# Decayed sums of the context in four blocks of time, with a reordered first stretch of loads

## What was changed

A second copy of the context, `ctxC`, is laid out on the host as four blocks of 32 time steps, each block with its 16 sequences one after the other. It is loaded into `rT` and squared in place; `dec` gets a buffer of its own. A block of 512 columns is scanned at once for block 0 and in halves of 256 for the others, after the last sum of the block before has been multiplied by the decay and added to the first column. Block 0 is scanned in the fill, the half blocks in steps 2, 3, 7, 10, 11 and 15, with the squares of blocks 1 to 3 at steps -7, -2 and 1. The statistics of tiles 0 to 2 are taken at once, the splitting of the bias rows moves to step -1. The loads get a new order: the first four tiles of `x` and the packed weights `wpk` stand first in SyncE's queue, `cols` and block 0 of `ctxC` in ScalarE's, and the context itself (1 MB) and `gate_w` come later and are waited for in step 6.

```diff
@@ build
-        dec = cw2[:, 0:G4, :].rearrange("p b t -> p (b t)")
+        rC = rT[:].rearrange("p b t -> p (b t)").rearrange("p (c b t) -> p c b t", c=NG, b=B)
+        dec = sb("dec", [P, 512])
@@ block.sync
             xv = a["x"].rearrange("(i p) d -> p i d", p=P)
+            sp.dma_start(x[:, 0:4, :], xv[:, 0:4, :]).then_inc(ld_x[0], 16)
+            sp.dma_start(wpk[:], a["wpk"]).then_inc(ld_w, 16)
             sp.dma_start(rowf[:, 0, :], a["rowb"]).then_inc(ld_rowf, 16)
-            for g in range(4):
-                sp.dma_start(x[:, 4 * g:4 * g + 4, :], xv[:, 4 * g:4 * g + 4, :]).then_inc(ld_x[g], 16)
-            for t_, n in ((wkv, "wkv"), (bd, "bd"), (we[:], "we")):
+            for k in range(1, NG):
+                sp.dma_start(rT[:, k * G4:(k + 1) * G4, :].rearrange("p b t -> p (b t)"),
+                             a["ctxC"][:, g512(k)]).then_inc(ld_ctx[k], 16)
+            sp.dma_start(x[:, 4:8, :], xv[:, 4:8, :]).then_inc(ld_x[1], 16)
+            sp.dma_start(x[:, 8:16, :], xv[:, 8:16, :]).then_inc(ld_x[2], 16)
+            sp.dma_start(ctxT[:], a["ctxT"]).then_inc(ld_d, 16)
+            for t_, n in ((gatew[:], "gate_w"), (wkv, "wkv"), (bd, "bd"), (we[:], "we")):
                 sp.dma_start(t_, a[n]).then_inc(ld_d, 16)
@@ block.scalar
-            act.dma_start(cols[:], a["cols"]).then_inc(ld_ctx[0], 16)
-            for k in range(NG):
-                act.dma_start(ctxT[:, g512(k)], a["ctxT"][:, g512(k)]).then_inc(ld_ctx[k], 16)
-            for t, n in ((wpk, "wpk"), (gatew, "gate_w")):
-                act.dma_start(t[:], a[n]).then_inc(ld_w, 16)
-            for k in range(NG):
-                act.wait_ge(ld_ctx[k], 32 if k == 0 else 16)
-                s.activation(rT[:, k * G4:(k + 1) * G4, :].rearrange("p b t -> p (b t)"), ctxT[:, g512(k)],
-                             ACT.Square).then_inc(ctx2, 1)
-            act.wait_ge(ld_w, 32)
+            act.dma_start(cols[:], a["cols"]).then_inc(ld_cols, 16)
+            act.dma_start(rT[:, 0:G4, :].rearrange("p b t -> p (b t)"), a["ctxC"][:, g512(0)]).then_inc(ld_ctx[0], 16)
+
+            def square(k):
+                act.wait_ge(ld_ctx[k], 16)
+                rk = rT[:, k * G4:(k + 1) * G4, :].rearrange("p b t -> p (b t)")
+                s.activation(rk, rk, ACT.Square).then_inc(ctx2, 1)
+
+            square(0)
+            act.wait_ge(ld_cols, 16)
             for t in range(FIRST, STOP):
...
                 j, k = divmod(t, STEPS)
+                if t in (-STEPS + 1, -2, 1):
+                    square(1 + (-STEPS + 1, -2, 1).index(t))
@@ block.tensor
                     ge(pe, s_gate, m)
                     ge(pe, s_v, m - 2)
-                    pe.wait_ge(ld_w, 32)
+                    pe.wait_ge(ld_w, 16)
...
                 if k == 6 and (b := tile(j)) is not None:
                     ge(pe, s_v, b)
+                    pe.wait_ge(ld_d, 112)
@@ block.vector
-            dve.wait_ge(ld_ctx[0], 32)
-            chain(v.tensor_scalar(dec, dec, col("decay"), None, ALU.mult))
+            dve.wait_ge(ld_cols, 16)
+            dec_ok = mark(v.tensor_scalar(dec[:], dec[:], col("decay"), None, ALU.mult))
...
             dve.wait_ge(ld_x[0], 16)
-            stats(x[:, 0, :], st1, mv1, ve1, 0, ln1_var)
...
-            for k in range(NG):
-                dve.wait_ge(ctx2, k + 1)
-                rg = rT[:, k * G4:(k + 1) * G4, :].rearrange("p b t -> p (b t)")
-                v.tensor_tensor_scan(rg, dec, rg, 0.0, ALU.mult, ALU.add).then_inc(rscan, 1)
-
+            for m in range(3):
+                stats(x[:, m, :], st1, mv1, ve1, m, ln1_var)
+
+            def split_rows():
+                dve.wait_ge(ld_rowf, 16)
...
+            def retain(c, half, halves):
+                nb = B // halves
+                dve.wait_ge(ctx2, c + 1)
+                dve.wait_ge(dchain, dec_ok)
+                rg = rC[:, c, half * nb:(half + 1) * nb, :]
+                if c > 0:
+                    if half == 0:
+                        dve.wait_ge(rscan, 2 * c - 1)
+                    chain(v.scalar_tensor_tensor(rg[:, :, 0], rC[:, c - 1, half * nb:(half + 1) * nb, T // NG - 1],
+                                                 col("decay"), rg[:, :, 0], ALU.mult, ALU.add))
+                rg = rg.rearrange("p b t -> p (b t)")
+                v.tensor_tensor_scan(rg, dec[:, 0:512 // halves], rg, 0.0, ALU.mult, ALU.add).then_inc(rscan, 1)
+
+            RETAIN = {2: (1, 0), 3: (1, 1), 7: (2, 0), 10: (2, 1), 11: (3, 0), 15: (3, 1)}
             for t in range(FIRST, STOP):
...
                 j, k = divmod(t, STEPS)
+                if t == -2 * STEPS:
+                    retain(0, 0, 1)
+                if t in RETAIN:
+                    retain(*RETAIN[t], 2)
+                if t == -1:
+                    split_rows()
                 if k == 0 and (m := tile(j + 2)) is not None:
 
                     dve.wait_ge(ln1_t, m + 1)
-                    dve.wait_ge(rscan, NG)
+                    dve.wait_ge(rscan, 1 + 2 * (m // NG))
...
-                if k == 1 and (m := tile(j + 3)) is not None and m > 0:
-                    dve.wait_ge(ld_x[m // 4], 16)
+                if k == 1 and (m := tile(j + 3)) is not None and m > 2:
+                    dve.wait_ge(ld_x[min(m // 4, 2)], 16)
                     stats(x[:, m, :], st1, mv1, ve1, m, ln1_var)
@@ kernel
+        "ctxC": c(i["ctx_1024"].transpose(2, 0, 1).reshape(D, B, NG, T // NG).swapaxes(1, 2)).reshape(D, TOK),
```

More of the change, by code:

```diff
@@ L184, in col @@
             return cols[:, k:k + 1]
-        ld_x = [sem(f"ld_x{g}") for g in range(4)]
+        ld_x = [sem(f"ld_x{g}") for g in range(3)]
+        ld_cols = sem("ld_cols")
         ld_ctx = [sem(f"ld_ctx{g}") for g in range(NG)]
@@ L485, in _ @@
                 s.activation(ctxT[:, g512(k)], bank[at_][:], ACT.Copy, scale=-1.0).then_inc(s_kw, 1)
-            act.wait_ge(ld_d, 80)
+            act.wait_ge(ld_d, 112)
+            act.wait_ge(ld_w, 16)
             act.wait_ge(p_wkv, 2)
@@ L714, in _ @@
                     mm(bank[6][:, 0:NE], xnT[:, i % 2, :], gatew[:], start=False).then_inc(p_sc, 1)
-            pe.wait_ge(ld_d, 80)
             pe.wait_ge(s_v, TILES)
@@ L921, in _ @@
             v.memset(top3[0:3, :], 1.0)
-            chain(v.memset(dec, 1.0))
-            chain(v.memset(dec.rearrange("p (b t) -> p b t", t=T)[:, :, 0:1], 0.0))
-            dve.wait_ge(ld_ctx[0], 32)
-            chain(v.tensor_scalar(dec, dec, col("decay"), None, ALU.mult))
+            decb = dec[:].rearrange("p (b t) -> p b t", b=B)
+            chain(v.memset(dec[:], 1.0))
+            chain(v.memset(decb[:, :, 0:1], 0.0))
+            dve.wait_ge(ld_cols, 16)
+            dec_ok = mark(v.tensor_scalar(dec[:], dec[:], col("decay"), None, ALU.mult))
             v.tensor_scalar(col("gamma1"), col("gamma1"), (1.0 + RMS_EPS) ** -0.5, None, ALU.mult)
@@ L930, in _ @@
             dve.wait_ge(ld_x[0], 16)
-            stats(x[:, 0, :], st1, mv1, ve1, 0, ln1_var)
[L933 to L938, removed]
-            for k in range(NG):
-                dve.wait_ge(ctx2, k + 1)
-                rg = rT[:, k * G4:(k + 1) * G4, :].rearrange("p b t -> p (b t)")
-                v.tensor_tensor_scan(rg, dec, rg, 0.0, ALU.mult, ALU.add).then_inc(rscan, 1)
+            for m in range(3):
+                stats(x[:, m, :], st1, mv1, ve1, m, ln1_var)
+            def split_rows():
+                dve.wait_ge(ld_rowf, 16)
+                chain(v.tensor_copy(rowb[:, 0, :], rowf[:, 0, :]))
+                chain(v.tensor_tensor(rowf[:, 1, :], rowf[:, 0, :], rowb[:, 0, :], ALU.subtract))
+                chain(v.tensor_copy(rowb[:, 1, :], rowf[:, 1, :]))
+                chain(v.tensor_tensor(rowf[:, 2, :], rowf[:, 1, :], rowb[:, 1, :], ALU.subtract))
+                v.tensor_copy(rowb[:, 2, :], rowf[:, 2, :]).then_inc(rows3, 1)
+            def retain(c, half, halves):
[11 more added lines that the diff above has]
+            RETAIN = {2: (1, 0), 3: (1, 1), 7: (2, 0), 10: (2, 1), 11: (3, 0), 15: (3, 1)}
             for t in range(FIRST, STOP):
@@ L959, in _ @@
                                     bank[2][:, 0:P].rearrange("p (t b) -> p t b", b=B),
-                                    rT[:, :, m * STEPS:(m + 1) * STEPS].rearrange("p b t -> p t b"), ALU.mult).then_inc(retd, 1)
+                                    rC[:, m // NG, :, m % NG * STEPS:(m % NG + 1) * STEPS].rearrange("p b t -> p t b"), ALU.mult).then_inc(retd, 1)
                 if k == 0 and (i := tile(j - 2)) is not None:
@@ L1091, in _ @@
                     v.memset(rowsd, 0.0).then_inc(rowsd_0, 1)
-                    dve.wait_ge(ld_d, 80)
+                    dve.wait_ge(ld_d, 112)
                     v.tensor_scalar(bcb[:, D:D + NX], bcb[:, D:D + NX], -1.0, None, ALU.mult)
```

## The computation

```python
def step(carry, xs):
    r, state = carry
    qt, kt, vt = xs                       # q = layernorm(x), k = v = ctx_1024
    r = decay * r + kt * vt
    retained = (qt * r).reshape(B, D)
    inp = retained @ Wi.T + bi
    gate = jax.nn.sigmoid(inp @ Wg.T + bg)
    blended = gate * state + (1.0 - gate) * inp
    state = jnp.tanh(blended @ A.T + inp @ Bm.T)
    out = state @ Wo.T + bo
    return ((r, state), out)

x = x + _L0_xattn_ref(_layernorm(x), ctx_1024, ctx_1024, ...)
x = x + _L0_ffn_ref(_layernorm(x), ...)            # 24 experts, top 2
x = x + _L1_xattn_ref(_layernorm(x), ctx_1024, _lenS2, ...)
x = x + _L1_ffn_ref(_layernorm(x), ...)
```

## Where the time went without the edit

| | us |
|---|---|
| median of 3 executions | 467.71 (466.07 to 468.37) |
| the profiled execution, its own time | 470.43 |
| span of its trace | 468.7 |
| TensorE (PE) busy | 396.8 |
| VectorE (DVE) busy | 332.1 |
| ScalarE (ACT) busy | 240.5 |
| GpSimd (POOL) busy | 206.7 |
| `gs` products (127), busy | 22.9 |

### Its profile

The page is one execution under the profiler, slowest core; times in us unless marked ns, Lnnn a source line. Parts: engine busy times, 40 slices in busy tenths (PEclk is TensorE's granted clock), DMA queues, the critical chain, the costliest instruction groups (busy, mean ns, idle before and its releaser), DMA issues. The chain is left out here.

```text
span 468.7 us, 10175 instructions
## 1 busy us (share of the span) xinstructions
PE 396.8 (85%) x2677; PEld 322.5 (69%) x2677; DVE 332.1 (71%) x1284; ACT 240.5 (51%) x956; POOL 206.7 (44%) x233
## 2 busy tenths in 40 slices
PE   0599999999995789889999991488999999999992
PEld 0476666676663278789889891366878787888761
DVE  5536778888646478567666661479999999989940
ACT  2123323333211174455555561677688788887771
POOL 1001254553426854100000004688788877667652
PEclk9989999999955599999999996569999999999997
DMA  7699800000001333322222211110100000000000
GB/s 227 201 413 411 276 30 24 29 30 30 29 24 34 102 103 127 113 69 63 64 65 62 68 47 42 30 29 19 25 11 25 24 19 8 13 8 12 13 13 17
DMA packets 31489, 34.53 MB, mean 74 GB/s; under 512 B 4900, under 2 KB 25834, under 8 KB 31306
## 3 DMA queue, kind: packets, MB, share of 16 engines
q1 hardware_dynamic: 27402, 25.54, 16.5%
q0 software_dynamic: 3024, 6.63, 4.5%
q10 hardware_dynamic: 1008, 1.72, 1.2%
HBM read 24.47 MB, written 9.41 MB: 72 GB/s over the span
## 5 line engine op out<-in xcount | busy, mean ns | idle before, releaser
L777 PE MATMUL bank<-ident,wx 128*128 128x128 f32 x608 | 82.0, 282 | 19.1 <-ACT wx L589 15.3
L777 PEld LDWEIGHTS bank<-ident,wx 128*128 128x128 f32 x608 | 71.9, 146 | 33.0 <-issue 17.4
L502 ACT ACTIVATE rT<-bank,wbuf 128x128 f32<-128x128 f32 x220 | 62.6, 368 | 51.7 <-PE bank L649 51.7
L463 ACT ACTIVATE sT<-bank 128x16 f32<-128x16 f32 x128 | 23.4, 183 | 85.2 <-PE bank L649 85.1
L649 PE MATMUL bank<-tiles_a,wbuf 128*128 128x128 f32 x440 | 59.2, 278 | 8.7 <-issue 8.4
L410 POOL DMA_INDIRECT wx<-said,rowD x16 | 22.8, 1426 | 95.3 <-DMA said<-tiles_a 90.3
L649 PEld LDWEIGHTS bank<-tiles_a,wbuf 128*128 128x128 f32 x440 | 53.4, 192 | 11.5 <-DVE tiles_a L1062 9.1
L649 PE MATMUL bank<-wbuf,rT 128*128 128x128 f32 x440 | 58.3, 275 | 1.5 <-ACT rT L502 1.5
L649 PEld LDWEIGHTS bank<-gs,wpk 128*128 128x128 f32 x256 | 42.4, 208 | 24.3 <-DVE gs L950 23.9
L649 PE MATMUL bank<-gs,wpk 128*128 128x16 f32 x256 | 51.1, 276 | 5.4 <-DVE gs L950 1.2
L649 PEld LDWEIGHTS bank<-wbuf,rT 128*128 128x128 f32 x440 | 53.5, 192 | 1.8 <-ACT rT L502 1.8
(11 more groups left out here) (221 smaller groups left out, 822.4 us busy)
## 6 DMA issues: line engine op xcount, KB each, us to landing
wx<-in_wx SPq DMA_DIRECT2D x1, 12336.0 KB, 34.9
tiles_a<-lists SPq DMA_DIRECT2D x55, 64.0 KB, 1.8
said<-tiles_a SPq DMA_DIRECT2D x55, 64.0 KB, 1.7
wx<-in_b SPq DMA_DIRECT2D x1, 1536.0 KB, 39.2
lists<-zeros POOLq DMA_DIRECT2D x20, 64.0 KB, 2.0
ctxT<-in_ctxT ACTq DMA_DIRECT2D x4, 256.0 KB, 7.5
x<-in_x SPq DMA_DIRECT2D x4, 256.0 KB, 9.7
res_dram<-x SPq DMA_DIRECT2D x16, 64.0 KB, 1.5
```

Of the source, the lines that this page charges most:

```text
L463: s.activation(sT[:, t * B:(t + 1) * B], bank[t // STEPS % 2][:, t % STEPS * B:(t % STEPS + 1) * B], ACT.Tanh).then_inc(state_ok, 1)
L502: ins = s.activation(hT[:, j % 2, tcol(c)], bank[2 + j % 2][:, tcol(c)], ACT.Gelu, bias=wbuf[:, j % 3, W_B1 + c:W_B1 + c + 1])
L777: return nc.tensor.matmul(o, i, ident[:], start=start, stop=True, is_transpose=True, skip_group_check=True)
```

## A guess before measuring

The prediction took the fill ahead of the 128 serial steps as the bound, since all later work waits for those steps. Its terms, -4.4 + 0.5 + 1.2 = -2.7 us, gave 465.0 us, range 462.2 to 468.2.

## Measured

Change in run time: -0.61%.

| | before | after |
|---|---|---|
| median, us | 465.97 (461.54 to 468.37, 17 runs) | 462.63 (460.16 to 469.60, 17 runs) |
| ratio, 95% interval | | 0.9939 (0.9914 to 0.9964) |

The kernel is 0.6% faster by the ratio, 3.3 us by the medians.

The account below looks back on a forecast made before the run.

Parts of the forecast that it names:

- The shorter fill: Fill before step 0: only one block must be scanned, product starting at 9.7 to 10.2 us, 4.4 us earlier.
- The weights: Loads in the fill: packed weights, second in their queue, there by 9 us; could take back one microsecond.
- The splitting of the rows: Between tile 1's last gate product and the second gs: 0.9 us, about half hidden behind TensorE; 0.5 us in the sum.
- The six half scans: In early serial steps where DVE idles 0.70 us or less: 0.85 us each with handover, costing 0.2 each, 1.2 in all.
- The second copy of the context: Loads awaited in step 6: 1 MB more, expected near 20 us, with step 6 near 23.
- The way to the slower side: Late loads: first product near 13 us, step 6 waits 3 us more, half scans 0.4 each; 471 us, chance of slower 0.09.
- the three terms of the prediction: Fill and early steps: -4.4 us for the fill, +0.5 for splitting the rows, +1.2 for the half scans; -2.7 us.

## Review

### Why the prediction was right

The prediction said 465.0 us, 2.7 us less, because the fill ahead of the 128 serial steps gets shorter; the measured median is 462.6, 3.3 us less, at ratio 0.9939 (0.9914 to 0.9964). The range held it, near its lower end. The forecast started from 467.71 us, the median of three executions; the 17 of the result have theirs at 465.97. Of the 2.4 us between forecast and result 1.7 are thus this starting point and 0.6 the gain. The gain was forecast to exceed 0.5% with a chance of 0.54; 0.6% was measured, and the interval reaches down to 0.4%.

**The main cause.** The first product of the retention needs only one scan of 1.23 us where it needed four, and its three inputs (first tiles of x, first block, packed weights) are there in time. It moved from 14.34 us to 8.45 and 9.51 in two traces, and step 0 from 20.73 to 14.83 and 15.89. Both halves are needed. With the new order of loads but all four blocks scanned ahead of the product, step 0 stood at 20.83 us and the kernel took 465.15 us (ratio 0.9992, 0.9957 to 1.0028). With the blocks but the former order of loads, the product started at 10.37, the matmul behind it waited until 14.44 for the weights, step 0 stood at 20.38 and the kernel took 468.34 us (ratio 1.0027, 0.9978 to 1.0076). Either half alone meets a limit near 14.4 us, the end of the scans or the landing of the weights, and so brought nothing here. The second of these runs also carries the additional 1 MB of the second copy, and the weights landed at 14.3 us in it against 11.6 in the kernel before; how much of the limit is the order and how much the added load is not shown.

**The shorter fill, forecast at 4.4 us.** Mechanism right, size low: 5.9 us in one trace, 4.8 in the other. The prediction put the normalised tile behind the scan, as before, and so left 0.5 to 1 us between scan and product; in the changed program the tile stands ahead of the scan, and the product followed 0.11 us after it. It also expected x at 6 us; first in its queue, it was there at 4.1. The time of step 0 follows the landing of block 0 (Square at 6.45 and 7.52 us), which differed by 1.07 us between the two executions.

**The weights, expected to take back up to one microsecond.** They took nothing: there by 7.8 us, needed at 8.86. But the prediction treated their move as a risk only; the run with the former order of loads shows it as a condition of the gain.

**The splitting of the rows, forecast at 0.5 us.** Right, and for the reason given. The 0.9 us of work delay the first gs product by 0.86 us (2.09 us behind step 0, before 1.23), but the second by 0.52 (3.17, before 2.65), because in the kernel before the matmul between them waited for TensorE's other work anyway. With the splitting moved to step 2, where it costs nothing, the fourth product stood 0.51 us closer to step 0; the gain is too small to show in the time (461.58 us).

**The six half scans, forecast at 1.2 us.** This term was too large: about 0.4 us. In the second trace four of them fell on steps that took 1.09 us because the matmuls were long, and there VectorE's idle time holds the 0.23 + 0.69 us: gs products 3, 4 and 5 came 1.10 and 1.13 us apart. The one in step 15 met a step of 0.88 us and lengthened it to 1.14, the one in step 11 lengthened its step to 0.98. The prediction took its idle time, 0.70 us, from a step at the faster pace and used it for all six. The last two show it best: the way from product 12 to 17 took 4.74 us, against 4.44 in the kernel before and also 4.44 with all four blocks scanned in the fill.

**The second copy of the context, expected near 20 us.** It was there by 14.7 us, the last of the loads awaited with it by 17.9, and nothing waited for them. The way to the slower side was put at 471 us; its own terms (1.3 us less at the first product, 0.5, 3 and 2.4 us more) make 472.3. None of its conditions came.

**The pace of the first steps, no term of the prediction.** The matmuls of the first steps are long (0.59 us for the one that closes a step, later 0.38), and a step then takes 1.09 us, not 0.88. The prediction let this stretch stand as it was in the kernel before. In the second trace of the changed kernel it cost 0.7 us of the lead between products 4 and 9; in the first trace, half scans included, 5.5 us between products 4 and 28, all that was left; with the splitting in step 2 nothing. It varies between executions.

**The sum.** Of the 4.84 us at step 0 in the second trace of the changed kernel, 0.52 goes to the splitting, about 0.4 to the half scans and 0.7 to the pace; 0.37 comes back at product 42, where the kernel before has one longer step. 3.54 us are left at the 50th product, and 3.3 in the medians. With the measured sizes the three terms of the prediction make 3.9 to 5.0 us, not 2.7: two errors that point the same way, too little gain in the fill (0.4 to 1.5 us) and 0.8 too much for the scans. That the total came out only 0.6 us off is in part luck: the pace, a loss for which the prediction has no term, lay on the other side in both traces.

**What stays open.** How the pace of the first steps bears on the time. With 11 extra matmuls in the fill one trace was 2.5 us ahead of the changed kernel at the 50th product; that execution took 459.95 us against 460.72, and the median, 462.71 us, was the same. Nor is it shown how much of a lead at the 50th product reaches the end of a single execution.

### What to carry to other kernels

When a serial loop waits for a precomputation over its whole length, compute only what the first steps need and put the rest, in pieces, into idle time of the loop; then see whether every other input of the first step lands before that point, for two limits at the same place hide one another and either repair alone shows nothing. Read the idle time that such a piece is to fill from the very steps where it will stand. Look at what a small transfer stands behind: 1.1 KB issued behind 640 KB on the same queue were usable at 7.99 us, when the large one landed (8.1).

### What the runs showed of the hardware that was not expected

The matmul of 128x512 in bf16 that closes each step took 0.59 us in the first steps although the granted clock read 1.00, and 0.38 us later at the same reading. Where the granted clock reads 0.50, as in the kernel before from about 30 to 33 us, it is again 0.59 us. So 1.00 in that column, the level of 2.4 GHz, does not by itself say that the matmuls run at it; the lengths have to be read as well. The first such matmul of 0.38 us started at 26.2 us in the trace before, at 47.5 and 30.5 us in the two traces of the changed kernel, and at 54.0 us with the loads in their former order; with all blocks scanned in the fill at 27.8, with the splitting of the rows in the fill at 32.0 and with it in step 2 at 21.7. With extra matmuls from 4.15 us on, the short length was there at 9.48 us.

The Trainium skill, "TensorE: Matmul & The Clock Gate", section "Part 1: The HAM clock gate (the "warmup" mystery)", says that "the default state is throttled, and activity releases the throttle". The run with the extra matmuls agrees (0.38 us at 9.48 and 13.82 us, where the changed kernel had 0.59 at 15.12); the first trace of the changed kernel, where TensorE was busy 14.94 of the 15 us from 30 to 45 us and its matmuls stayed at 0.59 us, does not fit it as plainly.
